# A recommendation tower whose TensorE program becomes one loop of eight passes, with no unrolled first block

### What is the reference?

```python
# ids: 2048 x 26; 26 tables of 128 columns; dense: 2048 x 128
e = jnp.stack([tbl_0[ids[:, 0]], ..., tbl_25[ids[:, 25]]], axis=1)
combined = jnp.concatenate([dense[:, None, :], e], axis=1)          # 2048 x 27 x 128
g = jnp.einsum('bfd,bgd->bfg', combined, combined)
iu, ju = jnp.triu_indices(27, k=1)
z = jnp.concatenate([dense, g[:, iu, ju]], axis=1)                  # 128 + 351
h = jnp.concatenate([z, dense], axis=1)                             # 607
h = jnp.maximum(h @ W_top1 + b_top1, 0.0)                           # 512
h = jnp.maximum(h @ W_top2 + b_top2, 0.0)                           # 256
y = h @ W_top3                                                      # 2048 x 1
```

### What was edited?

TensorE's loop makes eight passes: pass n works block n, and the layers of block n-1. In the first pass the layers of "block -1" run once on zeros; VectorE clears their operands at the start and raises the semaphores that the waits in the loop ask for, and counts on the other side are shifted by one pass. The first pass now has the loop's order: the layers' matmuls stand between the lookups and the products, and layer 1 waits there for all of the layer weights. ScalarE, VectorE and SyncE keep an unrolled first block; in it ScalarE rounds the dense features only after layer 1 on zeros is done, and VectorE makes the first 16 one-hot matrices of block 1 in two halves.

```diff
-            def lookup(n, t, first=False):
+            def lookup(n, t):
 
                 g = t // 2
                 if t % 2 == 0:
-                    if g >= 2:
-                        pe.wait_ge(oh_evac, n * OB + (g - 1))
-                    elif not first:
-                        pe.wait_ge(oh_evac, n * OB - g)
-                if first:
-                    pe.wait_ge(split_low, sum(item[0] <= t for item in TABLE_ITEMS))
+                    pe.wait_ge(oh_evac, n * OB + (g + 1))
+                pe.wait_ge(split_low, sum(item[0] <= t for item in TABLE_ITEMS))
...
-            def layer1(n, half):
+            def layer1(i, half):
                 if half == 0:
-                    pe.wait_ge(xd_high_ready, n + 1)
-                    pe.wait_ge(xd_low_ready, n + 1)
+                    pe.wait_ge(split_low, len(ITEMS))
+                    pe.wait_ge(xd_high_ready, i + 1)
+                    pe.wait_ge(xd_low_ready, i + 1)
...
             def steps(n):
                 for t in range(N_OH):
-                    lookup(n + 1, t)
+                    lookup(n, t)
                     if t % 2 and t // 2 < XB:
-                        transpose_rows(n + 1, 0, t // 2)
+                        transpose_rows(n, 0, t // 2)
                 for g in range(N_OH // 2, XB):
-                    transpose_rows(n + 1, 0, g)
+                    transpose_rows(n, 0, g)
                 layer1(n, 0)
-                transpose_rows(n + 1, 1, 0)
+                transpose_rows(n, 1, 0)
                 layer1(n, 1)
-                interactions(n + 1, 0)
-                transpose_rows(n + 1, 1, 1)
+                interactions(n, 0)
+                transpose_rows(n, 1, 1)
                 layer2(n)
-                transpose_rows(n + 1, 1, 2)
+                transpose_rows(n, 1, 2)
                 layer3(n)
                 for g in range(3, XB):
-                    transpose_rows(n + 1, 1, g)
-                interactions(n + 1, 1)
+                    transpose_rows(n, 1, g)
+                interactions(n, 1)
 
             pe.wait_ge(consts_ready, 2 + len(row_id))
-            for t in range(N_OH):
-                lookup(0, t, first=True)
-                if t >= 3 and t - 3 < XB:
-                    transpose_rows(0, 0, t - 3, first=True)
-            interactions(0, 0)
-            for g in range(XB):
-                transpose_rows(0, 1, g)
-            interactions(0, 1)
-            pe.wait_ge(split_low, len(ITEMS))
-            pe.wait_ge(small_ready, 32)
-            with pe.Fori(0, BLOCKS - 1) as n:
+            with pe.Fori(0, BLOCKS) as n:
                 steps(n)
-            layer1(BLOCKS - 1, 0)
...
+            layer1(BLOCKS, 0)
...
+            rows_to_xt(0, 1, 0)
+
+            act.wait_ge(l1_done, 2)
+            round_dense(0)
+            act.wait_ge(small_ready, 32)
+            for g in range(2, XB, 2):
                 rows_to_xt(0, 1, g)
-            act.wait_ge(small_ready, 32)
-            with act.Fori(0, BLOCKS - 1) as n:
+            with act.Fori(1, BLOCKS) as n:
                 steps(n)
...
             for i in range(2):
                 nc.vector.memset(bank_c[i][:, :], 0.0).then_inc(g_evac, 1)
+            nc.vector.memset(xd_high[:, :].bitcast(F32), 0.0).then_inc(xd_high_ready, 1)
+            nc.vector.memset(xd_low[:, :].bitcast(F32), 0.0).then_inc(xd_low_ready, 1)
+            nc.vector.memset(zt_high[:, :, :].bitcast(F32), 0.0).then_inc(z_high_ready, 1)
+            nc.vector.memset(zt_low[:, :, :].bitcast(F32), 0.0).then_inc(z_low_ready, 1)
+            nc.vector.memset(h1_high[:, :, :].bitcast(F32), 0.0).then_inc(h1_high_ready, 2)
+            nc.vector.memset(h1_low[:, :, :].bitcast(F32), 0.0).then_inc(h1_low_ready, 2)
+            dve.sem_inc(h2_ready, 2)
+            dve.sem_inc(y_copied, 2)
+            dve.sem_inc(y_out, 16)
+            dve.sem_inc(oh_evac, 2)
+            dve.sem_inc(x_evac_act, 1)
+            dve.sem_inc(x_evac_dve, 1)
...
-            make_onehots(1, 0, AHEAD)
+            make_onehots(1, 0, AHEAD // 2)
             g_from_psum(0, 0)
             rows_to_xt(0, 1, 1)
+            dense_low(0)
+            make_onehots(1, AHEAD // 2, AHEAD)
             rows_to_xt(0, 1, 3)
             g_from_psum(0, 1)
```

More of the change, by code:

```diff
@@ L168, in build @@
         z_in = [sem(f"z_in{t}") for t in range(3)]
+        zt_ones = sem("zt_ones")
         z_high_ready = sem("z_high_ready")
@@ L208, in x_evacuated @@
             if (j, g) in ON_DVE:
-                return x_evac_dve, n * X_DVE + sum(u in ON_DVE for u in upto)
-            return x_evac_act, n * X_ACT + sum(u not in ON_DVE for u in upto)
+                return x_evac_dve, n * X_DVE + (1 + sum(u in ON_DVE for u in upto))
+            return x_evac_act, n * X_ACT + (1 + sum(u not in ON_DVE for u in upto))
         def read_products(queue, tiles):
@@ L272, in store_y @@
             def store_y(n):
-                sp.wait_ge(y_copied, n + 2)
+                sp.wait_ge(y_copied, n + 3)
                 sp.dma_start(y[:, bass.ds(n * BLOCK, BLOCK)], y_row).then_inc(y_out, 16)
@@ L292, in _ @@
                 load_ids(part, 1)
-            sp.wait_ge(xd_low_ready, 1)
+            sp.wait_ge(xd_low_ready, 2)
             sp.wait_ge(xt_dense, 1)
             load_dense(1)
+            sp.wait_ge(zt_ones, 1)
             def steps(n, loads):
@@ L303, in steps @@
                         load_ids(part, n + 2)
-                    sp.wait_ge(xd_low_ready, n + 2)
+                    sp.wait_ge(xd_low_ready, n + 3)
                     sp.wait_ge(xt_dense, n + 2)
@@ L344, in _, with transpose_rows @@
         def _(pe):
-            def transpose_rows(n, j, g, first=False):
+            def transpose_rows(n, j, g):
                 here = 16 * len(ROW_BANKS[g])
@@ L352, in transpose_rows @@
                     pe.wait_ge(*x_evacuated(n, 0, XB + g - 2))
-                elif not first:
+                else:
                     pe.wait_ge(*x_evacuated(n - 1, 1, XB + g - 2))
@@ L364, in interactions @@
                 if j == 0:
-                    pe.wait_ge(oh_evac, n * OB + OB)
+                    pe.wait_ge(oh_evac, n * OB + (OB + 2))
                     pe.wait_ge(xt_dense, n + 1)
@@ L407, in split_product @@
                 return nc.tensor.matmul(out, w_h, a_l, start=False, stop=last)
-            def layer1(n, half):
+            def layer1(i, half):
                 if half == 0:
-                    pe.wait_ge(xd_high_ready, n + 1)
-                    pe.wait_ge(xd_low_ready, n + 1)
+                    pe.wait_ge(split_low, len(ITEMS))
+                    pe.wait_ge(xd_high_ready, i + 1)
+                    pe.wait_ge(xd_low_ready, i + 1)
                 else:
-                    pe.wait_ge(y_copied, n + 1)
+                    pe.wait_ge(y_copied, i + 1)
                 for m in range(2 * half, 2 * half + 2):
@@ L423, in layer1 @@
                         if m == 0 and t == 0:
-                            pe.wait_ge(z_high_ready, n + 1)
-                            low_ready = (z_low_ready, n + 2)
+                            pe.wait_ge(z_high_ready, i + 1)
+                            low_ready = (z_low_ready, i + 1)
                         last = split_product(out, w1_high[0:size, t + 1, mm], w1_low[0:size, t + 1, mm],
@@ L429, in layer1, with layer2 @@
                 last.then_inc(l1_done, 1)
-            def layer2(n):
-                pe.wait_ge(h1_low_ready, n * 2 + 1)
+            def layer2(i):
+                pe.wait_ge(h1_low_ready, i * 2 + 1)
                 for m in range(HID2 // P):
@@ L439, in layer2 @@
                         if m == 0 and t % 2 == 0:
-                            pe.wait_ge(h1_high_ready, n * 2 + (1 + t // 2))
-                            low_ready = (h1_low_ready, n * 2 + (1 + t // 2))
+                            pe.wait_ge(h1_high_ready, i * 2 + (1 + t // 2))
+                            low_ready = (h1_low_ready, i * 2 + (1 + t // 2))
                         last = split_product(out, w2_high[:, t, mm], w2_low[:, t, mm],
@@ L445, in layer2, with layer3 @@
                 last.then_inc(l2_done, 1)
-            def layer3(n):
+            def layer3(i):
+                pe.wait_ge(small_ready, 32)
                 for m in range(HID2 // P):
-                    pe.wait_ge(h2_ready, n * 2 + (m + 1))
+                    pe.wait_ge(h2_ready, i * 2 + (m + 1))
                     last = nc.tensor.matmul(bank_m[1][0:1, 0:BLOCK], w3[:, m:m + 1], h2[:, m, :],
@@ L455, in steps @@
                 for t in range(N_OH):
-                    lookup(n + 1, t)
+                    lookup(n, t)
                     if t % 2 and t // 2 < XB:
-                        transpose_rows(n + 1, 0, t // 2)
+                        transpose_rows(n, 0, t // 2)
                 for g in range(N_OH // 2, XB):
-                    transpose_rows(n + 1, 0, g)
+                    transpose_rows(n, 0, g)
                 layer1(n, 0)
-                transpose_rows(n + 1, 1, 0)
```

(109 more changed lines are left out.)

### What does the profiler show before the change?

How to read it: one execution, slowest core, us unless ns; L and a number is a source line. 1 busy time by engine, 2 the same in 40 slices (tenths; PEclk the granted TensorE clock), 3 DMA queues, 4 the chain that set the end, 5 groups by cost and what they waited for, 6 DMA issues and landing times.

```text
span 400.5 us, 14439 instructions
## 1 busy us (share of the span) xinstructions
PE 320.8 (80%) x6128; PEld 295.5 (74%) x6128; DVE 246.6 (62%) x674; ACT 108.9 (27%) x230; POOL 261.7 (65%) x279
## 2 busy tenths in 40 slices
PE   0249750799937999899989998999899989999157
PEld 0238640699935999799978997899789978997045
DVE  0469976279333693779387938693869386933001
ACT  1225440123402224222522242224222422242002
POOL 6777776577777677777777777777777777700000
PEclk9997996599969899999999999999999999999859
DMA  4999759343662444444974334449743674300200
GB/s 59 229 233 243 207 122 93 107 153 90 100 120 67 149 88 99 126 145 96 98 129 144 93 91 138 144 96 92 134 143 94 96 134 142 90 7 0 105 22 0
DMA packets 36236, 45.23 MB, mean 113 GB/s; under 512 B 18189, under 2 KB 29077, under 8 KB 36218
## 3 DMA queue, kind: packets, MB, share of 16 engines
q1 hardware_dynamic: 26974, 27.02, 34.1%
q0 software_dynamic: 8704, 17.84, 17.2%
q10 hardware_dynamic: 540, 0.13, 0.1%
HBM read 37.88 MB, written 7.09 MB: 112 GB/s over the span
## 4 chain that ended last, share of the span: by engine, by line
PE 72%; DMA 9%; issue 8%; DVE 7%; ACT 2%; SPq 2%; ACTq 0%
PE bank_oh L395 17%; PE bank_oh L396 15%; PE bank_c L374 13%; PE bank_x L356 7%; DMA stage<-tbl_dram 7%; PE bank_m L407 6%; PE bank_m L403 6%; PE bank_m L404 6%; DVE onehot L632 3%; PE bank_m L450 2%; DVE tab_low L616 2%; SPq L222 1%; DVE XT L648 1%; DMA prods_dram<-stage 1%; ACT stage L539 1%
## 5 line engine op out<-in xcount | busy, mean ns | idle before, releaser
L338 POOL DMA_INDIRECT rows<-tbl_dram,idx x272 | 260.9, 959 | 88.1 <-issue 81.1
L632 DVE TENSOR_SCALAR onehot<-ids_b,row_id 125x256 fp32r<-125x256 int32 x576 | 180.5, 388 | 17.3 <-DMA ids_b<-ids_onehot_dram 13.3
L395 PE MATMUL bank_oh<-onehot,tab_high 125*128 125x256 f32 x576 | 152.1, 301 | 30.4 <-DVE tab_low L616 17.4
L396 PE MATMUL bank_oh<-onehot,tab_low 125*128 125x256 f32 x576 | 145.4, 289 | 0.0
L395 PEld LDWEIGHTS bank_oh<-onehot,tab_high 125*128 125x128 f32 x576 | 113.6, 197 | 37.1 <-issue 32.7
L396 PEld LDWEIGHTS bank_oh<-onehot,tab_low 125*128 125x128 f32 x576 | 114.2, 198 | 0.0
L374 PE MATMUL bank_c<-XT 128*27 128x27 f32 x4096 | 52.4, 196 | 32.0 <-issue 23.1
L374 PEld LDWEIGHTS bank_c<-XT 128*27 128x27 f32 x4096 | 44.9, 107 | 40.8 <-issue 36.8
L505 ACT COPY XT<-bank_oh 128x256 f32<-128x256 f32 (+1 forms) x80 | 31.6, 482 | 91.2 <-PE bank_oh L396 88.3
L513 ACT COPY XT<-bank_x 128x512 f32<-128x512 f32 (+1 forms) x64 | 39.7, 620 | 20.4 <-PE bank_x L356 19.7
L356 PE MATMUL bank_x<-ident,rows 128*128 128x128 f32 x272 | 44.6, 288 | 0.0
(11 more groups left out here) (37 smaller groups left out, 232.4 us busy)
## 6 DMA issues: line engine op xcount, KB each, us to landing
prods_dram<-stage SPq DMA_DIRECT2D x8, 864.0 KB
ids_b<-ids_onehot_dram SPq DMA_DIRECT2D x8, 640.0 KB
rows<-tbl_dram,idx POOLq DMA_INDIRECT x272
ids_b<-ids_onehot_dram SPq DMA_DIRECT2D x8, 512.0 KB
stage<-tbl_dram SPq DMA_DIRECT2D x9, 448.0 KB
stage<-prods_dram SPq DMA_DIRECT2D x60, 31.5 KB
xd_raw<-dense_t_dram SPq DMA_DIRECT2D x8, 128.0 KB
stage<-prods_dram SPq DMA_DIRECT2D x32, 28.0 KB
```

The source lines that it names most:

```text
L338: nc.gpsimd.indirect_dma_start(out=rows[:, j, at, :], out_offset=None, in_=tables[ROW_FEATS[at] - 1], in_offset=bass.IndirectOffsetOnAxis( ...
L395: nc.tensor.matmul(out, tab_high[0:KROWS, at, :], moving, start=(k == 0), stop=False)
L396: last = nc.tensor.matmul(out, tab_low[0:KROWS, at, :], moving, start=False, stop=(k == KTS[t] - 1))
L632: nc.vector.tensor_scalar(onehot[0:KROWS, at % OH_RING, :], ids_b[0:KROWS, t, :], row_id[KTS[t]][0:KROWS, k:k + 1], None, ALU.is_equal).th ...
```

### How long did it take before?

| | before |
|---|---|
| time, median of 3 | 403.72 us |
| the profiled execution's own time | 402.34 us |
| its span in the profile | 400.5 us |
| mean granted TensorE clock | 0.94 |
| TensorE matmuls busy | 320.8 us (80%), 6128 matmuls |
| VectorE busy | 246.6 us (62%) |
| ScalarE busy | 108.9 us (27%) |
| GpSimd busy | 261.7 us (65%) |
| DMA queue "instruction" q8 | 12 packets, 0.20 MB |

### What happened to the run time?

New time over old: 0.9933, so faster.

The new kernel takes 401.84 us (median of 15, 397.85 to 403.59) against 403.89 us for the old one in the same comparison (median of 15, 399.84 to 405.96). The ratio is 0.9933, with a 95% interval of 0.9905 to 0.9962: 0.67% faster, or 2.7 us of 403.89.

The account below looks back on a forecast made before the run. Table loads and VectorE's splits bound to about 54 us, TensorE from the second loop pass. First pass ends 59.7 + 21.0 + 2.6 + 8.25 = 91.5 us against 90.5 us: 403.7 + 1.0 = 404.7 us, range 399.5 to 409.5 us.

Parts of the forecast that it names:

- the halts that remain: TensorE's products, first pass: one set of first-run halts remains with one code copy, taken as the old loop's, 8.25 us.
- the point of the old kernel that the new one is compared with: Old kernel's point matching the new first pass's end: one steady pass, 41.5 us, ahead of 132.06 us, at 90.5 us.
- The layers cannot start before the last weight is split: First pass, layers on zeros: they wait for the last weight split, 56.51 + 3.15 = 59.66 us.
- The layers with the lookups' start behind them: Loop pass from first layer matmul to the next pass's second lookup matmul: 173.59 - 152.58 = 21.0 us.
- the low clock behind the wait: First pass, after TensorE idles: about 28 matmuls every 0.21 us instead of 0.12 us, 2.6 us more.
- The other side as it was named: First pass: code fetched ahead during weight wait and layers, about 3 of 8.25 us remain, 399.5 us; chance of faster 0.27.
- The risk named on the slow side: The only pass's products: a long halt like the 11.19 us one, giving 408 us; chance of slower overall 0.40.

### Why was the prediction wrong?

The prediction was 404.7 us, slower by 1 us, with the larger chance on slower; measured was 401.84 us, faster by 0.67% (0.38% to 0.95%). The time lay in the range of 399.5 to 409.5 us, the direction was wrong. The first pass was forecast to end at 91.5 us, 1 us behind the old kernel, and nothing was forecast to change after that. What failed are two terms of the sum: the halts that remain (8.25 us, measured 6.47 us) and the point of the old kernel that the new one is compared with (90.5 us, measured as 91.3 us).

**The main cause of the outcome.** TensorE halts when it runs program text for the first time, and the change takes away one of two copies of that text. Written out again in front of the loop, with nothing else changed, the first pass made the kernel take 414.02 us, 3.3% (13 us) more than with one copy; in the profile the pass behind it took 50.86 us instead of 41.26 us, 8.55 us of it in halts, and between 90 and 140 us TensorE fetched 6 code packets instead of one. All five measured kernels with two copies of the products' text and the full ids transfer halt in the products of their second pass, for 7.3 to 8.6 us; the new kernel, with one copy, does not. Whether the place of the text in memory plays a part besides was not tried. Against that stand the layers on zeros, 2.2% (8.8 us: the ratio to the old kernel is 1.0264 with them and 1.0047 without, both with two copies), and 0.47% (1.9 us) for what else the new pass has, most of it waits that now stand in the loop (0.4% when they alone were put into the old kernel). 13.4 - 8.8 - 1.9 = 2.7 us is the measured gain; the sum closes by construction, since it is made of the same ratios. Between the profiled executions the same three terms are 8.1, 4.9 and 2.7 us and leave 0.5 us. So the directions are well shown and the sizes of the first two only to some 4 us.

**Only one such set of halts should remain, and it was taken as the loop's, 8.25 us.** Right in kind, for one set remained, and wrong in size: it was taken from the old loop's first pass and measured 3.32 + 1.44 + 1.71 = 6.47 us (6.69 us in the first pass of the kernel of 414.02 us). This term alone, 1.8 us too long, is enough for the wrong sign: with 6.47 us the forecast's first pass would have ended 0.8 us ahead of the old kernel and not 1 us behind. The timed price of the second copy, 13 us, is larger than the 9.6 us that the profile of the 414.02 us kernel has in its second pass (that profile was its fastest execution, 409.96 us). Where the rest lies in the slower executions no profile shows.

**The layers cannot start before the last weight is split, forecast at 59.66 us.** Right: the first one started at 59.31 us after 5.78 us of idling, 59.08 us being the end of the last split. But the wait probably cost next to nothing. With the first pass written out and its layers left out, keeping the wait for the weights moved the first products from 57.06 to 60.77 us and left the end of the halt in them where it was, at 70.97 against 71.33 us. There the code fetch would have taken that time anyway; no run takes the wait out of the new kernel itself. The layers with the lookups' start behind them were put at 21.0 us, which is slightly long: the row at 173.59 us is the fourth lookup matmul of that pass, the second is at 173.35 us. Measured was 89.62 - 59.31 = 30.3 us with 6.47 us of halts and some 2.5 us for the low clock, which leaves 21.3 us.

**2.6 us were added for the low clock behind the wait.** The mechanism was right: after the wait matmuls went out every 0.21 us, up to 62.6 us, and then every 0.12 us. The granted clock was 0.50 from 59.3 to 62.5 us, behind 5.78 us without a matmul, and 1.00 from 63 to 67 us: 1.2 and 2.4 GHz. The Trainium skill, "TensorE: Matmul & The Clock Gate", section "Part 1: The HAM clock gate", has TensorE fall from 2.4 to 1.2 GHz on an idle stretch and give start-to-start gaps twice as long; the trace agrees (0.21 against 0.12 us a matmul of 256 columns, almost twice). The slow stretch behind the wait was some 15 matmuls long and not 28, so 15 x 0.09 = 1.4 us; another of 12 came behind the halts, in layer 2, 1.1 us. That both together come near 2.6 us is luck.

**The old kernel's corresponding point was put one pass of 41.5 us ahead of its start on block 2, at 90.5 us.** This is the second step that failed. The pass of 41.5 us was the one behind the last halts of the old kernel: it began at the low clock (mean 0.96) and was followed by passes of 40.2 us. In the new kernel that slow start falls on the pass before it (41.26 us), and the next takes 40.44 us. So the old kernel's comparable point is 172.97 - 40.44 - 41.26 = 91.3 us, 0.8 us later than forecast, and the new first pass ended at 89.62 us, not at 91.5 us. At the start of block 3's lookups the new kernel was 1.65 us ahead; the forecast had it 1 us behind. Of these 2.65 us, 1.9 us are the first pass, nearly all of it the halts, and 0.8 us the point of comparison.

**Terms that were missing.** The loop's waits for table splits, weights and small inputs, long fulfilled, now stand in every pass. Passes at full clock grew from 40.20 to 40.50 us; the same waits put in the old kernel gave 40.46 us and 0.4% (1.6 us) more time. So the lead of 1.65 us in the profiled pair was 0.18 us when the last products were sent out. Their transfer then landed 3.50 us after its start instead of 4.86 us, a lead of 1.54 us (the section on the hardware has what went with it), and the last layers gave back 0.8 us: 27 of their matmuls went out at the low clock, 21 in the old kernel.

**What the halts are made of, and what the forecast did not see.** The 11.19 us halt of the old first block looked like a cost of the code. It was a cost of the code while 1.15 MB of block 1's ids were being broadcast to 128 partitions: with that transfer cut to one partition, so that block 1 is looked up by wrong ids, the halt was 1.47 us and the old kernel took 393.5 us, 2.1% less. The new kernel, cut in the same way, gained 0.9% (397.42 us), and its lead was gone: the gain of the change hangs on that transfer. In the new kernel the layers on zeros run in that time instead: its first products start at 67.2 us, when the transfer is nearly through (its queue falls silent before 70 us), and halt 3.32 us. With the layers left out of a written-out pass, products that started 10.1 us sooner came out of their halt only 2.0 us sooner. So a good part of layer 1 on zeros seems to be paid from a stretch that the old kernel lost.

**The other side as it was named** (code fetched ahead under the wait and the layers, only 3 of 8.25 us left, 399.5 us) had the right direction for a reason that the runs bear out in part: the first halt was 3.32 us instead of 6.50 us, but all halts together were 6.47 us. That they are shorter because code was fetched ahead is not shown. The risk named on the slow side, a halt of 11.19 us in the only pass, did not come: the first halt began at 68.89 us, with the transfer all but over, where the old kernel's began at 59.51 us.

### What carries over to other kernels?

A copy of a long loop body costs its first run: count the copies of the text, look for "issue" halts that appear in first runs only, and set the whole of them against the work that an added idle pass does. Before pricing such a halt, see what the DMA engines move in it, for it may be a transfer that can be placed elsewhere. When two traces are compared by a steady pass, take one from behind the last disturbance, since the pass that follows a halt starts at the low clock; and waits moved into a loop to save a copy are paid in every pass.

### What did the runs show of the hardware?

TensorE's code arrives by DMA while the kernel runs: the old kernel fetched 12 packets (0.20 MB) on q8 and the new one 6 (0.10 MB). The Trainium skill, "Trainium Architecture — The Big Picture", section "The software stack", puts the moving of the instruction streams to the load of the program; here packets of an instruction queue come all through the first passes (from 45 to 135 us in the old kernel), and the measurement decides.

Between 50 and 68 us, with 1599 data packets of q1 in flight, the old kernel got no code packet; with the transfer cut it got two. The Trainium skill, "DMA: Bandwidth & Descriptors", section "Queues, rings and completion order", has each DMA engine take turns between its queues packet by packet. No run here tells whether the code's packet waited for its turn or a chain of requests behind it did.

A code packet may also slow a data transfer. The last product transfer (0.88 MB, nothing else running) took 4.80 to 5.00 us in the five kernels in which one q8 packet falls beside it, and 3.48 to 3.50 us in the three in which none does. In the kernel before, the window from 371 to 377 us:

```profile
q1 hardware_dynamic: 144, 0.88, 36.5%
q8 instruction: 1, 0.02, 1.0%
```

and in the new one, the same window:

```profile
q1 hardware_dynamic: 228, 0.91, 37.7%
```

Which kernel has the packet there seems to follow where its text lies, not how much of it there is: the slow one of 414.02 us is among the three. That the packet is the cause of the 1.3 us was not tried by itself.
